# A mixture-of-experts slot table from the six chosen keys of each token, in place of digit one-hots over all 64 experts

## The chip, the core and the metric

The kernel runs on one core of one Trainium2 chip. The metric is the device time of one execution in microseconds (us), the median over several executions; smaller is better.

## The reference

Eight batches of 512 tokens with 256 features pass through a linear-attention block and then a routed feed-forward block, both with a layer norm ahead and behind and a residual sum. The part that the change touches is the routing:

```python
scores = softmax(xf @ gate_w.T)                 # 4096 tokens, 64 experts
gate_vals, idx = top_k(scores, 6)               # six experts per token
pos = cumsum(onehot(idx))[own expert] - 1       # how many earlier choices took this expert
buf = full((64, 128), N); buf[idx, pos] = token # slots: 128 rows per expert, choices past 128 are dropped
xe = xpad[buf]                                  # rows of each expert, gathered by slot
ye = silu(xe @ w1) * (xe @ w3) @ w2             # per expert
routed = sum over a token's six choices of gate_val * ye[expert, pos]
```

The kernel needs, for each of 64 experts and 128 positions, the number of the token that sits there: the slot table, 128 partitions (position) by 64 columns (expert).

## The kernel before, in words

**Stages.** Block i is 512 tokens: four tiles of 128 partitions. Ten steps run a pipeline over the eight blocks: step i does the projections of block i, the attention output of block i-1 and the router and shared expert of block b = i-2. Steps 3 to 6 are a loop, 0 to 2 and 7 to 9 are written out (step 7 is called deferred, 8 flush, 9 final). Then 64 experts follow, each with a gather, two products and a scatter, and at last the sum and norm of the output. Every engine runs its own instruction list in program order; semaphores join them.

**Router of a block.** VectorE (DVE) takes the softmax of the logits (L970 to L983, with ScalarE (ACT) for the exponential), the eight largest values (L987, `max`), marks the six chosen ones by `match_replace` (L991) and writes `sel`, a 0/1 table of 128 tokens by 4 tiles by 64 experts (L995). `penalty` (L996) is N for every expert that was not chosen. TensorE (PE) counts earlier choices with triangular and all-one matrices (`positions`, L1338 to L1341). DVE adds counts and penalty into `posi` (L1041), an integer position for every one of the 256 (tile, expert) columns, and then adds the block's choices to `taken` (L1044, L1046).

**Digit one-hots.** `posi` is split into a low digit of 8 and a high digit of 16 (L1064, L1065) and cast to 16-bit floats (L1066, L1067). `onehots` (L935) compares the digits with counted constants for all 64 experts: per tile one 128x512 compare (L940), one 128x1024 compare (L941), and one multiplication by the token's code (L945). PE multiplies the two one-hots in 32 small matmuls, eight experts at a time (`queue_table`, L1183), into a 128x512 table which DVE adds up over the blocks (`add_table`, L881).

**The end of the routing.** In the final step the 128x512 table holds every expert's codes in 8 lane groups; `slot_operands` (L1009) masks and spreads them, 8 matmuls (L1411) bring them into 128x64 form, and `index` (L854) makes the row numbers for gather and scatter. GpSimd (POOL) waits for this index, and also for the DMA of the last block's token rows (`dma_rows`, L448), ahead of the first gather (L455).

**Order around the change on DVE.** In a loop step the last stretch is: third hidden chunk, `taken`, digits, statistics of the attention output (L786, `output_stats`), the mask of the key-value product (L1031), the one-hots, statistics of the residual (L786, `residual_stats`). Behind `output_stats` POOL computes an inverse root and a shift (L370, L378), ACT normalises (L520), POOL adds into the residual in two halves (L438), and `residual_stats` needs both halves. Behind `residual_stats` POOL again computes root and shift, ACT writes the normed rows (L520 in `rows_for_experts`), and PE transposes them (`rows_T`, L1199, through the helper at L1148) for the router of the next step.

**SyncE (SP) near the end.** It waits until ACT has copied the seventh block's shared-expert result (`act_z`), sends it out (L282), issues the weights of experts 4 to 7 in eight DMAs (L276, L277) and only then the last block's token rows (L298).

Of the kernel before, what the change touches and what calls it, by code (L numbers as in the profile page):

```python
# [25 lines left out]
P = 128  # L26
# [12 lines left out]
HI, LO = 16, 8  # L39
GE = P // HI  # L40
G = E // GE
# [10 lines left out]
def build(nc, x, wq, wk, wv, wu, wo, gate_w, w13, w2, sw13, sw2, out):  # L52
    ctx = ExitStack()
    with ctx:  # L54
# [21 lines left out]
        onehot_hi = sb("onehot_hi", [P, T, G, HI, GE], F16)  # L76
        onehot_lo = sb("onehot_lo", [P, T, LO, E], F16)
# [4 lines left out]
        iota_hi = sb("iota_hi", [P, G, HI, GE], F16)  # L82
        iota_lo = sb("iota_lo", [P, LO, E], F16)
        token_code = sb("token_code", [P, B, T])
        slot_dump = sb("slot_dump", [P, 1])
        own_hi = sb("own_hi", [P, HI])
        own = sb("own", [P, GE])
        neg_half = sb("neg_half", [P, T * H])
        table = sb("table", [P, G, LO, GE])
# [43 lines left out]
        slot_codes = un.rearrange("p t d -> p (t d)").rearrange("p (g h l) -> p g h l", g=G, h=HI)  # L133
        logit, penalty = (a.take(T, E) for _ in range(2))
# [5 lines left out]
        posi, lo_i, hi_i = (sb(n, [P, T, E], I32) for n in ("posi", "lo_i", "hi_i"))  # L140
        lo_h, hi_h = sb("lo_h", [P, T, E], F16), sb("hi_h", [P, T, E], F16)
# [11 lines left out]
        for room in range(WB):  # L153
# [27 lines left out]
            dve_slots pe_code dve_index  # L181
# [162 lines left out]
        def _(pool):  # L344
# [7 lines left out]
            pool.memset(table[:, :, :, :], 0.0)  # L352
# [28 lines left out]
            pool.iota(iota_hi[:, :, :, :], pattern=[[0, G], [1, HI], [0, GE]], base=0, channel_multiplier=0, allow_small_or_imprecise_dtypes=True)  # L381
            pool.iota(iota_lo[:, :, :], pattern=[[1, LO], [0, E]], base=0, channel_multiplier=0, allow_small_or_imprecise_dtypes=True)
# [373 lines left out]
        def _(dve):  # L756
# [42 lines left out]
            nc.vector.tensor_reduce(own[:, :], ident[:, :].rearrange("p (h e) -> p e h", e=GE), AX.X, ALU.add)  # L799
            nc.vector.tensor_reduce(own_hi[:, :], ident[:, :].rearrange("p (h e) -> p h e", e=GE), AX.X, ALU.add)  # L800
# [15 lines left out]
            PER_N, PER_Q, PER_R = 2, 5 + 10, 14  # L816
            MOVED = {B - 1: 11 - 2 - 1, B: 2 + 2 - 11 - 1, B + 1: 1}
            SLOTS = 2 + 4
# [35 lines left out]
            def index(ch):  # L854

                dve.wait_ge(S["pe_code"], 1)
                cd = bank[0][:, 0:E]
# [9 lines left out]
            def body(i):  # L867
# [636 lines left out]
```

## Time and profile before

| | us |
|---|---|
| median of 3 executions | 632.36 (631.71 to 636.21) |
| the profiled execution's own time | 632.24 |
| its span, first to last instruction | 630.5 |
| PE busy in the span | 482.1 (76%) |
| DVE busy | 348.2 (55%) |
| ACT busy | 287.3 (46%) |
| POOL busy | 312.8 (50%) |
| mean granted TensorE clock | 0.922 of full speed |

Times in the trace count from the start of the span. A row of the timeline gives start, duration, engine, line, operation, output and input, and in brackets how long the engine idled ahead of it and for whom.

### The profile page before, as it was taken

Reading aid. Unit: us, or ns where it says so; the run is one execution under the profiler, and the core shown is the slowest. Engines: PE = TensorE matmul, PEld = TensorE weight load, DVE = VectorE, ACT = ScalarE, POOL = GpSimd, SP = SyncE. Lnnn points to the kernel's source line nnn. Section 1 sums busy time; section 2 is a strip of 40 time slices with the busy share of each in tenths; the row PEclk is TensorE's granted clock in tenths of the full one; section 3 lists DMA queues with packets and bytes.
Section 4 is the critical chain, followed back from the end, with each engine's and each line's share of the span. In section 5 each row is a group of like instructions: output and inputs, shape, how many; then the busy total and the mean of one; then the engine's idle time right before and its main releaser. Section 6 shows DMA issues by size and latency. Waiting matters only on the chain. (4 is left out here: it accounts for less than half of the span.)

```text
span 630.5 us, 9837 instructions
## 1 busy us (share of the span) xinstructions
PE 482.1 (76%) x2976; PEld 388.3 (62%) x2976; DVE 348.2 (55%) x1003; ACT 287.3 (46%) x658; POOL 312.8 (50%) x295
## 2 busy tenths in 40 slices
PE   2988998998989989894859398789888888792000
PEld 2777787887978879784747275456555555561000
DVE  5365898898988989779799501101101110110895
ACT  6464546545465554634442144334444443451243
POOL 4123243242432324225240357878777787774586
PEclk9999999999999999998888799989989998996555
DMA  9900100111001010014201649999999999977794
GB/s 299 373 35 1 43 2 35 43 34 42 0 33 42 33 42 0 34 43 126 73 19 49 195 119 269 262 258 265 254 243 275 251 276 245 273 159 136 233 321 158
DMA packets 60858, 88.14 MB, mean 140 GB/s; under 512 B 5426, under 2 KB 44308, under 8 KB 60820
## 3 DMA queue, kind: packets, MB, share of 16 engines
q1 hardware_dynamic: 48532, 68.79, 34.4%
q0 software_dynamic: 12288, 18.88, 14.9%
q8 instruction: 18, 0.29, 0.2%
q14 instruction: 20, 0.16, 0.1%
HBM read 61.18 MB, written 26.48 MB: 139 GB/s over the span
## 5 line engine op out<-in xcount | busy, mean ns | idle before, releaser
L1096 DVE TENSOR_TENSOR work<-work,bank 128x176 f32<-128x176 f32 x64 | 21.6, 338 | 189.2 <-ACT work L716 189.2
L463 POOL DMA_INDIRECT sums<-work,scatter_rows x64 | 101.6, 1587 | 32.7 <-ACT work L729 11.6
L370 POOL TENSOR_TENSOR small<-small,neg_half 128x4 f32<-128x4 f32 (+1 forms) x40 | 42.4, 1059 | 104.2 <-DVE small L792 88.7
L1434 PE MATMUL bank<-work 128*128 128x352 f32 x256 | 91.2, 481 | 0.0
L390 POOL TENSOR_TENSOR hT_lo<-work,hT_hi 128x512 fp32r<-128x512 f32 (+1 forms) x24 | 31.7, 1324 | 91.9 <-ACT hT_hi L506 91.9
L455 POOL DMA_INDIRECT work<-token_rows,gather_rows x64 | 63.4, 990 | 27.9 <-issue 27.0
L1452 PE MATMUL bank<-work 88*128 88x256 f32 x256 | 67.9, 389 | 0.0
L1424 PE MATMUL bank<-ident,work 128*128 128x128 f32 x128 | 27.4, 296 | 38.4 <-DMA work<-token_rows,gather_rows 38.4
L1148 PE MATMUL bank<-ident,work 128*128 128x128 f32 x192 | 28.6, 296 | 34.3 <-ACT work L520 18.2
L1434 PEld LDWEIGHTS bank<-work 128*128 128x128 f32 x256 | 45.5, 198 | 14.6 <-issue 1.7
L1424 PEld LDWEIGHTS bank<-ident,work 128*128 128x128 f32 x128 | 15.3, 145 | 55.4 <-DMA work<-token_rows,gather_rows 45.1
L1452 PEld LDWEIGHTS bank<-work 88*128 88x128 f32 x256 | 45.3, 197 | 4.1 <-issue 0.2
L1148 PEld LDWEIGHTS bank<-ident,work 128*128 128x128 f32 x192 | 22.8, 151 | 39.3 <-issue 16.9
L729 ACT ACTIVATE work<-bank,work 128x256 f32<-128x256 f32 x64 | 30.4, 474 | 33.0 <-PE bank L1452 29.9
L1139 PE MATMUL bank<-w_hi,xT_hi 128*128 128x256 f32 (+1 forms) x128 | 44.1, 344 | 0.6 <-ACT work L590 0.6
L716 ACT ACTIVATE work<-bank 128x176 f32<-128x176 f32 x64 | 20.3, 318 | 50.8 <-PE bank L1434 50.8
L1140 PE MATMUL bank<-w_lo,xT_hi 128*128 128x256 f32 (+1 forms) x128 | 43.0, 336 | 0.0
L1141 PE MATMUL bank<-w_hi,xT_lo 128*128 128x256 f32 (+1 forms) x128 | 43.0, 336 | 0.0
L1139 PE MATMUL bank<-x2T_hi,s_hi 128*128 128x512 f32 (+1 forms) x96 | 39.8, 415 | 0.7 <-ACT work L548 0.7
L710 ACT ACTIVATE work<-bank 128x256 f32<-128x256 f32 x64 | 24.3, 380 | 32.2 <-PE bank L1424 32.2
L1141 PE MATMUL bank<-x2T_hi,s_lo 128*128 128x512 f32 (+1 forms) x96 | 38.3, 399 | 0.0
L1140 PE MATMUL bank<-x2T_lo,s_hi 128*128 128x512 f32 (+1 forms) x96 | 38.2, 398 | 0.0
(153 smaller groups left out, 1259.9 us busy)
## 6 DMA issues: line engine op xcount, KB each, us to landing
work<-w SPq DMA_DIRECT2D x64, 352.0 KB, 4.9
work<-w SPq DMA_DIRECT2D x64, 192.0 KB, 5.1
work<-sums SPq DMA_DIRECT2D x32, 256.0 KB, 4.1
token_rows<-work SPq DMA_DIRECT2D x8, 640.0 KB, 3.2
sums<-work SPq DMA_DIRECT2D x1, 4224.0 KB, 17.3
resid<-x SPq DMA_DIRECT2D x8, 512.0 KB, 8.8
sums<-work SPq DMA_DIRECT2D x8, 512.0 KB, 2.9
result<-work SPq DMA_DIRECT2D x16, 256.0 KB, 2.9
```

Of the source, the lines that this page charges most:

```text
L370: pool.tensor_tensor(out_, in_, neg_half[:, 0:in_.shape[1]], ALU.pow).then_inc(S[done], 1)
L390: pool.tensor_tensor(hT_lo[0:w, j, :], hT[0:w, j, :], hT_hi[0:w, j, :].bitcast(F32), ALU.subtract).then_inc(S["pool_hT"], 1)
L455: pool.indirect_dma_start(out=xe[:, e % XS, :], out_offset=None, in_=rows, in_offset=bass.IndirectOffsetOnAxis(ap=gather_rows[:, e:e + 1], ...
L463: pool.indirect_dma_start(out=sums[e % NS], out_offset=bass.IndirectOffsetOnAxis(ap=scatter_rows[:, e:e + 1], axis=0), in_=ye[:, e % YS, : ...
L729: nc.scalar.activation(ye[:, e % YS], bank[6 + e % 2][:, 0:D], ACT.Copy, scale=xe[:, e % XS, D + e:D + e + 1]).then_inc(S["act_ye"], 1)
L1139: nc.tensor.matmul(out_, ah, bh, start=first, stop=False)
L1140: nc.tensor.matmul(out_, ah, bl, start=False, stop=False)
L1141: last = nc.tensor.matmul(out_, al, bh, start=False, stop=last_)
L1148: last = nc.tensor.transpose(bank[banks[c_]][:, tile_of(t)], src[:, t, c_ * P:(c_ + 1) * P], ident[:, :])
L1424: last = nc.tensor.transpose(bank[e % 2][:, c_ * P:(c_ + 1) * P], xe[:, e % XS, c_ * P:(c_ + 1) * P], ident[:, :])
L1434: last = nc.tensor.matmul(bank[2 + e % 2][:, 0:2 * F], xeT[:, e % 2, c_, :], w13_sb[slot][:, c_, :], start=(c_ == 0), stop=(c_ == K - 1))
L1452: last = nc.tensor.matmul(bank[6 + e % 2][:, 0:D], hidT[0:FH, e % 2, c_, :], w2_sb[slot][0:FH, c_, :], start=(c_ == 0), stop=(c_ == 1))
```

## The change

The table is built from the six chosen experts of each token alone. `positions` gains one matmul per tile that adds 4096 x (expert + 1) to every count (`expert_base`), and one multiplication by `sel` turns this into a key for each chosen expert and zero for the others; `penalty` goes. `choices` takes the eight largest keys per tile (the first six are the chosen ones), makes integers of them and splits them into position (low 12 bits) and expert; both are written twice, side by side, as 16-bit floats. `onehots` compares them with 128 positions and 64 experts, one compare each for all 24 (tile, choice) columns. 24 matmuls give the 128x64 table directly, so `slot_operands`, its 8 matmuls and the constants `own` and `own_hi` go, and `index` reads the table itself. In the flush step the one-hots, which stood in two halves ahead of and behind `output_lo`, stand behind it in one piece.

```diff
@@ DVE, set-up @@
-            nc.vector.tensor_reduce(own[:, :], ident[:, :].rearrange("p (h e) -> p e h", e=GE), AX.X, ALU.add)
-            nc.vector.tensor_reduce(own_hi[:, :], ident[:, :].rearrange("p (h e) -> p h e", e=GE), AX.X, ALU.add)
@@ DVE, index @@
-                dve.wait_ge(S["pe_code"], 1)
-                cd = bank[0][:, 0:E]
+                dve.wait_ge(S["dve_table"], B)
+                cd = table[:, :]
@@ DVE, add_table @@
-                    tb = table[:, :].rearrange("p g l e -> p (g l e)")
-                    nc.vector.tensor_tensor(tb, tb, bank[bank_][:, :], ALU.add).then_inc(S["dve_table"], 1)
+                    nc.vector.tensor_tensor(table[:, :], table[:, :], bank[bank_][:, 0:E], ALU.add).then_inc(S["dve_table"], 1)
@@ DVE, one-hots @@
-                    for t in tiles_:
-                        nc.vector.tensor_tensor(onehot_lo[:, t], lo_h[:, t:t + 1, :].to_broadcast([P, LO, E]), iota_lo[:, :, :], ALU.is_equal)
-                        last = nc.vector.tensor_tensor(onehot_hi[:, t], hi_h[:, t].rearrange("p (g o e) -> p g o e", g=G, o=1).to_broadcast([P, G, HI, GE]), iota_hi[:, :, :, :], ALU.is_equal)
-                    ch.link(last)
+                def choices():
+                    for t in range(T):
+                        last = nc.vector.max(key8[:, t, :], keys[:, t, :])
+                    ch.link_apart(last)
+                    ch.link(nc.vector.tensor_copy(key_i[:, :].rearrange("p (t j) -> p t j", t=T), key8[:, :, 0:TOPK]))
+                    nc.vector.tensor_scalar(pos_i[:, :], key_i[:, :], CHOICE - 1, None, ALU.bitwise_and)
+                    ch.link(nc.vector.tensor_scalar(e_i[:, :], key_i[:, :], CHOICE.bit_length() - 1, None, ALU.logical_shift_right))
+                    nc.vector.tensor_copy(pos_h[:, :, :], pos_i[:, :].rearrange("p (j o) -> p j o", o=1).to_broadcast([P, J, 2]))
+                    ch.link(nc.vector.tensor_copy(e_h[:, :, :], e_i[:, :].rearrange("p (j o) -> p j o", o=1).to_broadcast([P, J, 2])))
+                def onehots(b_):
+                    def matches(out_, numbers, counted):
+                        n = counted.shape[1] // 2
+                        return nc.vector.tensor_tensor(out_.rearrange("p j (n q) -> p j n q", q=2),
+                                                       numbers.rearrange("p j (o q) -> p j o q", o=1).to_broadcast([P, J, n, 2]),
+                                                       counted.rearrange("p (o n q) -> p o n q", o=1, q=2).to_broadcast([P, J, n, 2]), ALU.is_equal)
+                    ch.link_apart(matches(onehot_e[:, :, :], e_h[:, :, :], iota_e[:, :]))
+                    matches(onehot_pos[:, :, :], pos_h[:, :, :], iota_pos[:, :])
@@ DVE, flush step @@
                     output()
-                    onehots(b - 1, (0, 1))
                     output_lo()
-                    onehots(b - 1, (2, 3))
+                    onehots(b - 1)
                     output_stats()
@@ DVE, keys @@
-                    ch.link(nc.vector.tensor_scalar(penalty, replaced[:, :, 0:E], 0.0, float(N), ALU.is_ge, ALU.mult))
-                    nc.vector.tensor_tensor(posi[:, :, :], bank[2][:, 0:T * E].rearrange("p (t e) -> p t e", t=T), penalty, ALU.add).then_inc(S["dve_pos"], 1)
+                    nc.vector.tensor_tensor(keys, bank[2][:, 0:T * E].rearrange("p (t e) -> p t e", t=T), sel[:, :, :], ALU.mult).then_inc(S["dve_pos"], 1)
@@ PE @@
-                    for g in range(G):
-                        for t in range(T):
-                            last = nc.tensor.matmul(bank[bank_][:, g * LO * GE:(g + 1) * LO * GE],
-                                                    onehot_hi[:, t, g].rearrange("p h e -> p (h e)"), onehot_lo[:, t, :, g * GE:(g + 1) * GE],
-                                                    start=(t == 0), stop=(t == T - 1))
+                    for j in range(J):
+                        last = nc.tensor.matmul(bank[bank_][:, 0:E], onehot_pos[:, j, :], onehot_e[:, j, :], start=(j == 0), stop=(j == J - 1))
                         nc.tensor.matmul(at_, before[:, :], sel[:, t, :], start=True, stop=False)
+                        nc.tensor.matmul(at_, ones[0:1, :], expert_base[:, t, :], start=False, stop=False)
-                    pe.wait_ge(S["dve_slots"], 1)
-                    for g in range(G):
-                        last = nc.tensor.matmul(bank[0][:, g * GE:(g + 1) * GE], slot_codes[:, g].rearrange("p h l -> p (h l)"), own[:, :], start=True, stop=True)
```

DVE's list at the end of a loop step before, from the digits to the first pair of compares (`work` and `small` are shared scratch buffers, `bank` is PSUM):

```order
L1064 TENSOR_SCALAR lo_i<-posi 128x256
L1065 TENSOR_SCALAR hi_i<-posi 128x256
L1066 CAST lo_h<-lo_i 128x256
L1067 CAST hi_h<-hi_i 128x256
L786 BN_STATS small<-bank 128x6 x4
L789 BN_AGGR small<-small 128x2 x4
L791 TENSOR_SCALAR small<-small 128x4
L792 TENSOR_SCALAR small<-small 128x4
L1031 TENSOR_TENSOR work<-bank,block_mask 128x256
L940 TENSOR_TENSOR onehot_lo<-lo_h,iota_lo 128x512
L941 TENSOR_TENSOR onehot_hi<-hi_h,iota_hi 128x1024
```

The last pair stands four times, and four multiplications (L945) follow. The same place now (line numbers of the changed file):

```order
L936 CAST key_i<-key 128x24
L937 TENSOR_SCALAR pos_i<-key_i 128x24
L938 TENSOR_SCALAR e_i<-key_i 128x24
L939 CAST pos_h<-pos_i 128x48
L940 CAST e_h<-e_i 128x48
L785 BN_STATS small<-bank 128x6 x4
L788 BN_AGGR small<-small 128x2 x4
L790 TENSOR_SCALAR small<-small 128x4
L791 TENSOR_SCALAR small<-small 128x4
L1027 TENSOR_TENSOR work<-bank,block_mask 128x256
L946 TENSOR_TENSOR onehot_e<-e_h,iota_e 128x1536
L946 TENSOR_TENSOR onehot_pos<-pos_h,iota_pos 128x3072
```

Four `max` instructions stand ahead of it and four 128x384 multiplications behind. Nothing moved past the statistics; four instructions on 256 columns became nine on 24 or 48 (the `max` on 64), and eight compares became two.

DVE's list at the end of the routing before, in the final step, from the multiplications by the token's code to the index:

```order
L945 TENSOR_SCALAR onehot_lo<-onehot_lo,token_code 128x512 x4
L932 SCALAR_TENSOR_TENSOR work<-work,bank 128x512
L933 SCALAR_TENSOR_TENSOR work<-work,bank 128x512
L881 TENSOR_TENSOR table<-table,bank 128x512
L1015 TENSOR_TENSOR work<-table,own 128x512
L1018 TENSOR_REDUCE work<-work 128x64
L1019 TENSOR_TENSOR work<-work,own_hi 128x1024
L859 TENSOR_SCALAR work<-bank 128x64
```

And now:

```order
L957 TENSOR_SCALAR onehot_e<-onehot_e,token_code 128x384 x4
L928 SCALAR_TENSOR_TENSOR work<-work,bank 128x512
L929 SCALAR_TENSOR_TENSOR work<-work,bank 128x512
L877 TENSOR_TENSOR table<-table,bank 128x64
L856 TENSOR_SCALAR work<-table 128x64
```

The index follows the table's addition at once; three large instructions on DVE, and between them and the index eight matmuls on PE, are gone.

## Rows read from the trace of the kernel before

**Rows 1.** Windows, one loop step: stretch, length, busy us (x instructions) per engine.
```profile
143.00:183.00 40.00, 37.18 (x277) 32.74 (x278) 35.42 (x103) 21.84 (x48) 13.57 (x12) 1.00 0.08 29
```

**Rows 2.** Waits of PE, 60 to 290 us: total us, times, longest.
```profile
PE bank L1148 <- ACT work L520: 7.8, 6, 1.6
PE bank L1229 <- DVE x2T_lo L763: 2.9, 6, 1.3
PE bank L1148 <- DVE posi L1041: 2.8, 5, 0.6
```

**Rows 3.** Timeline of PE, from a loop step's rows_T on.
```profile
182.70 1.09 PE L1148 MATMUL bank<-ident,work 128*128 128x128 f32 x8 [1.59 <-ACT work L520]
183.63 1.10 PE L1188 MATMUL bank<-onehot_lo,onehot_hi 128*128 128x64 f16 x32
```

**Rows 4.** Timeline of DVE, from the digits to the residual statistics.
```profile
165.15 1.36 DVE L1065 TENSOR_SCALAR hi_i<-posi 128x256 int32<-128x256 int32 x1
...
169.51 0.41 DVE L940 TENSOR_TENSOR onehot_lo<-lo_h,iota_lo 128x512 f16<-128x512 f16 x1
169.84 0.68 DVE L941 TENSOR_TENSOR onehot_hi<-hi_h,iota_hi 128x1024 f16<-128x1024 f16 x1
...
172.32 1.51 DVE L940 TENSOR_TENSOR onehot_lo<-lo_h,iota_lo 128x512 f16<-128x512 f16 x1
...
175.69 1.14 DVE L945 TENSOR_SCALAR onehot_lo<-onehot_lo,token_code 128x512 f16<-128x512 f16 x4 [0.16 <-DVE onehot_hi L941]
176.75 1.40 DVE L786 BATCH_NORM_STATS2 small<-resid 128x6 f32 x4
```

**Rows 5.** Timeline of POOL beside it: shift, and the two residual halves.
```profile
170.49 0.42 POOL L378 TENSOR_TENSOR small<-small 128x4 f32<-128x4 f32 x1
172.16 2.82 POOL L438 TENSOR_TENSOR resid<-resid,work 128x512 f32 x2 [1.25 <-ACT work L520]
```

**Rows 6.** Groups by form on DVE: busy us, mean ns, idle before.
```profile
L902 DVE TENSOR_TENSOR work<-work 128x1024 f32<-128x1024 f32 x8 | 9.8, 1223 | 0.0
...
L987 DVE MAX8 small<-small 128x8 f32<-128x66 f32 x32 | 4.9, 215 | 0.0
...
L971 DVE TENSOR_TENSOR work<-bank,small 128x256 f32<-128x256 f32 x8 | 3.4, 425 | 0.3
```

**Rows 7.** Timeline of ACT and DVE in the flush step, around output_lo.
```profile
298.72 0.60 ACT L506 ACTIVATE oT_hi<-bank 128x512 fp32r<-128x512 f32 x1 [0.17 <-PE bank L1148]
...
299.10 1.28 DVE L763 TENSOR_TENSOR oT_lo<-bank,oT_hi 128x512 fp32r<-128x512 f32 x2
```

**Rows 8.** Timeline of POOL, DVE and PE, flush to final step.
```profile
319.62 1.26 POOL L390 TENSOR_TENSOR hT_lo<-work,hT_hi 128x512 fp32r<-128x512 f32 x1 [2.89 <-ACT hT_hi L506]
...
319.69 1.28 DVE L1046 TENSOR_TENSOR taken<-taken,small 128x64 bf16<-128x64 bf16 x1
...
328.09 3.03 DVE L945 TENSOR_SCALAR onehot_lo<-onehot_lo,token_code 128x512 f16<-128x512 f16 x4
...
321.07 1.94 PE L1148 MATMUL bank<-ident,work 128*128 128x128 f32 x8 [3.22 <-issue]
```

**Rows 9.** Timeline at the end of the routing: SP's DMA issues.
```profile
343.07 0.40 SPq L282 DMA_DIRECT2D sums<-work  x1
...
347.99 0.40 SPq L298 DMA_DIRECT2D token_rows<-work  x1
```

**Rows 10.** Line L298, all eight issues.
```profile
DMA to landing us min/median/max: 3.2/3.2/8.8
```

**Rows 11.** Timeline: the index on DVE, and POOL's first gather.
```profile
353.37 0.23 DVE L859 TENSOR_SCALAR work<-bank 128x64 f32<-128x64 f32 x1 [2.04 <-PE bank L1411]
...
354.61 0.28 DVE L865 SCALAR_TENSOR_TENSOR scatter_rows<-work,slot_dump,small 128x64 uint32<-128x64 f32 x1
...
357.69 1.20 POOL L455 DMA_INDIRECT work<-token_rows,gather_rows  x1 [8.89 <-issue]
```

**Rows 12.** Timeline of POOL at the start: the first shift.
```profile
7.57 0.54 POOL L378 TENSOR_TENSOR small<-small 128x4 f32<-128x4 f32 x1
```

More of the change, by code:

```diff
@@ L75, in build @@
         hT_hi, hT_lo = sb("hT_hi", [P, 3, L], F32R), sb("hT_lo", [P, 3, L], F32R)
-        onehot_hi = sb("onehot_hi", [P, T, G, HI, GE], F16)
-        onehot_lo = sb("onehot_lo", [P, T, LO, E], F16)
+        onehot_pos = sb("onehot_pos", [P, J, P], F16)
+        onehot_e = sb("onehot_e", [P, J, E], F16)
         ident = sb("ident", [P, P])
@@ L81, in build @@
         ones = sb("ones", [P, P], BF16)
-        iota_hi = sb("iota_hi", [P, G, HI, GE], F16)
-        iota_lo = sb("iota_lo", [P, LO, E], F16)
+        iota_pos = sb("iota_pos", [P, P], F16)
+        iota_e = sb("iota_e", [P, E], F16)
+        expert_base = sb("expert_base", [1, T, E], BF16)
         token_code = sb("token_code", [P, B, T])
         slot_dump = sb("slot_dump", [P, 1])
-        own_hi = sb("own_hi", [P, HI])
-        own = sb("own", [P, GE])
         neg_half = sb("neg_half", [P, T * H])
-        table = sb("table", [P, G, LO, GE])
+        table = sb("table", [P, E])
         taken = sb("taken", [P, E], BF16)
@@ L132, in build @@
         x2T = y_sb.rearrange("p t d -> p (t d)").rearrange("p (k l) -> p k l", k=K)
-        slot_codes = un.rearrange("p t d -> p (t d)").rearrange("p (g h l) -> p g h l", g=G, h=HI)
-        logit, penalty = (a.take(T, E) for _ in range(2))
+        logit, keys = (a.take(T, E) for _ in range(2))
         xg = a.take(T, ROW)
@@ L139, in build @@
         assert a.at <= WORK
-        posi, lo_i, hi_i = (sb(n, [P, T, E], I32) for n in ("posi", "lo_i", "hi_i"))
-        lo_h, hi_h = sb("lo_h", [P, T, E], F16), sb("hi_h", [P, T, E], F16)
+        key8 = sb("key8", [P, T, 8])
+        key_i, pos_i, e_i = (sb(n, [P, J], I32) for n in ("key_i", "pos_i", "e_i"))
+        pos_h, e_h = sb("pos_h", [P, J, 2], F16), sb("e_h", [P, J, 2], F16)
         sel = sb("sel", [P, T, E], BF16)
@@ L351, in _ @@
             pool.memset(taken[:, :], 0.0)
-            pool.memset(table[:, :, :, :], 0.0)
+            pool.memset(table[:, :], 0.0)
             pool.memset(padded[:, :, E:E + 2], 2.0).then_inc(S["pool_const"], 1)
@@ L943, in onehots @@
+                    matches(onehot_pos[:, :, :], pos_h[:, :, :], iota_pos[:, :])
                     code_b = at(token_code, b_)
-                    for t in tiles_:
-                        last = nc.vector.tensor_scalar(onehot_lo[:, t], onehot_lo[:, t], code_b[:, t:t + 1], None, ALU.mult)
-                    if tiles_[-1] == T - 1:
-                        last.then_inc(S["dve_onehot"], 1)
+                    for t in range(T):
+                        of_t = onehot_e[:, t * TOPK:(t + 1) * TOPK, :]
+                        last = nc.vector.tensor_scalar(of_t, of_t, code_b[:, t:t + 1], None, ALU.mult)
@@ L949, in body @@
+                    last.then_inc(S["dve_onehot"], 1)
                 if flush:
@@ L1063, in body @@
                         chosen_before()
-                    nc.vector.tensor_scalar(lo_i[:, :, :], posi[:, :, :], LO - 1, None, ALU.bitwise_and)
-                    ch.link(nc.vector.tensor_scalar(hi_i[:, :, :], posi[:, :, :], LO.bit_length() - 1, None, ALU.logical_shift_right))
-                    nc.vector.tensor_copy(lo_h[:, :, :], lo_i[:, :, :])
-                    ch.link(nc.vector.tensor_copy(hi_h[:, :, :], hi_i[:, :, :]))
+                    choices()
                     if final:
```

36 lines of the change are left out of this document (13 added, 23 removed).

## The prediction

> **What bounds the kernel now.** I read the windows by stage first, then PE's waits, then the timelines around the waits. In a loop step PE is busy 37.18 of 40 us and DVE 35.42 [rows 1]: two engines near their limit, so what counts is where PE stands still. Over the attention stage PE waits 7.8 us for the normed rows of rows_T, 2.9 us for x2T_lo and 2.8 us for `posi` [rows 2]. In one step that is 1.59 us ahead of rows_T [rows 3], about 0.56 for `posi` (2.8 over five) and some 0.3 for x2T_lo.
>
> The 1.59 us are the end of a chain through four engines: output_stats, POOL's root and shift, ACT's normalisation, POOL's two residual halves, residual_stats, root, shift, ACT's rows, rows_T. The one-hots stand on DVE ahead of residual_stats, and the chain also passes POOL while they run. There the two engines shut each other out: the 128x512 compare takes 0.41 us at 169.51 and 1.51 us at 172.32 [rows 4], where POOL's L438 began at 172.16 [rows 5]; POOL's shift took 0.42 us at 170.49, in the midst of the compares [rows 5]. So an instruction of one waits until one of the other has ended.
>
> At the end of the routing a second chain runs. DVE waits 2.04 us for L1411 and ends the index at 354.61 + 0.28 = 354.89 [rows 11]. But the first gather starts at 357.69, and it also needs the last token rows. SP issues those at 347.99, behind the eight weight loads, and the slowest of its eight such DMAs took 8.8 us [rows 9, 10]; I take that for this one: 347.99 + 8.8 = 356.8. The rows, not the index, are late. The queue ahead of them starts with the z rows at 343.07 [rows 9], which wait for PE.
>
> **The change, part by part**, against the profiled execution (632.24 us: a span of 630.5 and 1.74 around it; the median shown is 0.12 above).
>
> *Penalty, keys and matmuls in a step.* `penalty` and its link go, about 0.5 us on DVE (an instruction of 0.29 and its round trip; bounds 0.2 and 0.5), and so `posi`'s successor comes 0.5 sooner and PE's 0.56 shrinks to nearly nothing. 32 table matmuls in 1.10 us are about 0.03 each [rows 3]: eight fewer give 0.25 back, four one-row ones in `positions` cost 0.12 if they cost the same (bounds nothing and 0.4). What PE does with the 0.5: the hidden chunk ahead of the digits waits for PE, so that part of DVE moves with it. I take 0.45 a step.
>
> *Choices for digits.* Before, four instructions on 256 columns, of which hi_i stood 1.36 us because POOL held it up [rows 4]. Now four `max` (0.215 us each [rows 6], at most 0.86 for four) and five tiny ones, about 0.2 each with two more links. The wait for POOL stays: the first cast meets the same POOL instruction. Net +0.1 us a step; bounds -0.4 (no meeting) and +0.6.
>
> *One-hots.* Old: the pair of 0.41 and 0.68 four times and multiplications of 1.14 in all, stretched to 176.75 - 169.51 = 7.24 us by the two residual halves [rows 4]. New compares: 512 more columns cost 0.68 - 0.41 = 0.27 us [rows 4], so 1536 columns take 0.95 and 3072 take 1.75, and the multiplications about 1.05. The source that repeats a pair is not in the trace. Its lower bound is this rate; its upper bound is one column at a time as L902 goes, 1.223 us for 1024 [rows 6], 1.8 and 3.6 us. I take the lower: the destination and types are those of the old compares, and L971, which reads one value again and again, runs 256 columns in 425 ns [rows 6], no slower than its like.
>
> The Trainium skill (Vector Engine (DVE) Microarchitecture Reference, section 5.1) says that a compare of 16-bit operands takes two elements a tick if the innermost run of each is at least two with step one; the repeated pair just meets that. Its section 5.2 speaks against: a port reads at full rate only in runs of two adjacent 4-byte words, 1.73 ns a column instead of 1.054 where one source hops, and a pair is one word. By the first the sum stays as it is; by the second, as an estimate from that page, the compares would take 1.6 times as long.
>
> Now the port. The compares start at 169.51. onehot_e ends near 170.46, its link lets POOL's shift (170.49) through, onehot_pos runs to about 172.4. ACT's rows come as before, so POOL's first half starts at 172.4 instead of 172.16 and ends near 173.65 (half of 2.82 is 1.4 with a meeting, 1.25 without); one multiplication, the second half to 175.2, the other three to 176.0. residual_stats starts at 176.0 instead of 176.75: 0.7 us. If the shift misses its gap, it and all behind it wait for onehot_pos, and the gain is 0.5. DVE alone saves over a microsecond, but POOL's halves are late next: less work for DVE does not bring them much sooner.
>
> So a step is shorter by 0.45 - 0.1 + 0.7, about 1.0 us (0.7 to 1.25). This holds in the five periods from one rows_T to the next that have one-hots between them (PE waits six times, the first of them short): 5.0 us.
>
> *Flush.* oT_lo (299.10, two of 0.64) had stood behind half the one-hots although ACT's second half ended at 298.72 + 0.60 = 299.32 [rows 7]. Now DVE is free for it: the second copy starts at 299.36 instead of about 299.75, 0.4 us sooner, and PE's output product with it. All one-hots then fit ahead of output_stats, which waits for that product.
>
> *Flush to final.* `taken` started at 319.69, just behind POOL's 319.62, and so stood 1.28 us; PE began rows_T at 321.07 when it ended [rows 8]. Without penalty DVE is 0.3 us ahead of POOL here and should slip in. That brings PE 1.3 us, of which the multiplications, held up to 3.03 us by POOL at 328.09 [rows 8], give some back, as they meet POOL again. I take 0.8; bounds 0 and 1.4.
>
> *End of routing.* The one-hots' last part, L1015 to L1019 and L1411 go: the index comes some 6 us sooner (353.37 less the table's addition near 347.2). Cover: the DMA of the token rows at 356.8. Value 0, at most 357.69 - 356.8 = 0.9 us if POOL's start-up had hung on the index. All that the gathers gain is what PE's earlier work moves the z rows at 343.07. The four extra matmuls stand ahead of it: +0.1.
>
> *Start.* Two reductions on DVE ahead of the weights' low parts go. Their successors read two SBUF tensors like L902 and come 0.5 us sooner, on top of POOL's first root, whose shift already stood 0.54 us [rows 12]. I take +0.4 us; bounds 0 and 0.7. The table's clearing and the shorter constants lie off the path.
>
> Sum: 0.4 - 5.0 - 0.4 - 0.8 + 0.1 + 0 = -5.7 us, 626.5 us by the profiled execution and 626.6 on the median.
>
> **Rivals.**
>
> *The repeated pair runs slow* (slower than before). The compares take up to 1.8 and 3.6 us; then onehot_e holds up POOL's shift by 0.9 us and onehot_pos the first half by 2.4, and residual_stats starts near 178.4: 1.65 later, less 0.35, is +1.3 us in each of five periods. In flush the one-hots end about 1 us behind the product, and 1 us more is lost in the final step. 0.4 + 6.5 + 1.0 + 1.0, about +9, 641 us. It decides from about 3.4 us for onehot_pos and onehot_e together up (0.7 more than taken), where the 0.7 a step is gone. For: the form is new to this trace. Against: L971 [rows 6]. The Trainium skill (the same page, section 5.2) is this rival at about half its price.
>
> *POOL takes it all back.* The shift misses its gap in every step, choices cost 0.5 and the race at 319.69 is lost: 0.45 - 0.5 + 0.5 a step, 2.3 us in five periods, less flush 0.4, plus 0.4 + 0.1: about 630.2 us. For: gaps of 0.1 us decide both races. Against: the same pattern should win or lose alike each time.
>
> *The shortened end pays.* If the gather hung on the index and not on the token rows, up to 6 us more, 620.6. Against: POOL waits for `dma_rows` in the program, and 347.99 + 8.8 lies past the index.
>
> **How the numbers follow.** Forecast (625 to 628) 0.55; POOL takes it back 0.20; slow pair 0.14; the end pays, or every meeting with POOL falls well, 0.11. A measurement tells about 1% (6.3 us) from no change. Faster by more than 1%, below 626.0: the last case and half of the forecast's lower part, 0.11 + 0.24 = 0.35. Slower by more than 1%, above 638.7: 0.12, most of the slow pair. The rest, 0.53, is within 1%; the forecast's own -5.7 lies just inside. Range 622 to 633.5: it leaves out most of the slow pair and the end's full price.
>
> **What would show it.** Right: onehot_e near 0.95 and onehot_pos near 1.75 us; PE's wait for `posi`'s successor near 0; its wait ahead of rows_T still about 1 us; rows_T to rows_T about 38.4 instead of 39.4 us; the index far ahead of the first gather, and that gather still some 14.6 us behind the z rows. Wrong: a compare over 2.5 us; a rows_T wait that is gone (then POOL's halves were not the limit); a first gather that follows the index.

## The result, and the profile after

| | before | after |
|---|---|---|
| median, us | 633.6 (18 runs, 629.8 to 638.7) | 628.4 (18 runs, 624.3 to 632.5) |
| ratio after / before | | 0.9911, 95% interval 0.9887 to 0.9935 |
| the profiled execution's own time, us | 632.24 | 629.89 |
| its span, us | 630.5 | 628.0 |

Two executions ran in a slower state, one of 1717.3 us in run 3 and one of 634.84 us in run 5, and are left out of the ratios.

The change is 0.9% faster, 5.6 us by the ratio (4.1 to 7.2), where 5.7 had been forecast. The sum came out; its parts did not. Five marks on the way show it (each is the start of the row named; the last column adds up the prediction's terms to there):

| mark | before | after | difference | predicted by then |
|---|---|---|---|---|
| PE's first logits | 68.70 | 69.92 | +1.22 | +0.4 |
| logits of the step before flush, five periods on | 265.10 | 258.71 | -6.39 | -4.6 |
| logits of the flush step | 306.84 | 301.51 | -5.33 | -5.0 |
| logits of the final step | 326.34 | 321.31 | -5.03 | -5.8 |
| z rows on SP (the result of the seventh block's shared expert), and 14.6 us on the first gather | 343.07 | 339.47 | -3.60 | -5.7 |

The five periods gave 7.6 us instead of 5.0, and from there to the z rows 2.8 us were lost where 1.1 more should have come. Behind the first gather there is no difference clear of the spread: gather to end of span is 272.8 us before, 273.9 after, and between 270 and 279 over all the profiles of this study. So the single profiled pair says -3.6, less than the ratio. The two profiled executions lie 1.4 us below and 1.5 us above the medians of their kernels; which part of the program this comes from (0.5 to 3.6 us over the interval) is not accounted for.

A loop step on the whole (window as in [rows 1]):

```profile
143.00:183.00 40.00, 39.15 (x299) 34.60 (x294) 33.79 (x99) 22.71 (x49) 14.67 (x13) 1.00 0.08 29
```

PE is busy 39.15 of 40 us instead of 37.18; DVE fell from 35.42 to 33.79. One engine is the bound now. PE's waits over the attention stage (as in [rows 2]):

```profile
PE bank L1218 <- DVE x2T_lo L762: 4.1, 6, 1.3
PE bank L1140 <- ACT work L519: 0.3, 2, 0.2
```

Of 7.8 us for the normed rows 0.3 are left, the 2.8 us for `posi` are gone, and the wait for x2T_lo grew from 2.9 to 4.1. DVE's stretch in one step, with the two rows of POOL that belong to it (as in [rows 4, 5]):

```profile
163.98 0.61 DVE L936 CAST key_i<-key 128x24 int32<-128x24 f32 x1
...
167.26 0.16 DVE L791 TENSOR_SCALAR small<-small 128x4 f32<-128x4 f32 x1
...
167.66 0.95 DVE L946 TENSOR_TENSOR onehot_e<-e_h,iota_e 128x1536 f16<-128x1536 f16 x1
168.72 1.76 DVE L946 TENSOR_TENSOR onehot_pos<-pos_h,iota_pos 128x3072 f16<-128x3072 f16 x1
170.39 3.08 DVE L957 TENSOR_SCALAR onehot_e<-onehot_e,token_code 128x384 f16<-128x384 f16 x4
173.40 0.74 DVE L785 BATCH_NORM_STATS2 small<-resid 128x6 f32 x2
...
168.65 0.20 POOL L376 TENSOR_TENSOR small<-small 128x4 f32<-128x4 f32 x1
170.10 2.79 POOL L437 TENSOR_TENSOR resid<-resid,work 128x512 f32 x2 [1.25 <-ACT work L519]
```

The compares take 0.95 and 1.76 us as forecast, and POOL's shift slips into the gap at 168.65 as forecast. From the first compare to residual_stats it is 173.40 - 167.66 = 5.74 us, before 7.24; 6.5 had been forecast.

PE's `positions` in the changed kernel, the first rows of one of eight alike:

```profile
154.40 0.20 PE L1329 MATMUL bank<-sel,before 128*128 128x64 bf16 x1
154.53 0.20 PE L1330 MATMUL bank<-expert_base,ones 1*128 1x64 bf16 x1
154.66 0.20 PE L1333 MATMUL bank<-taken,ones 128*128 128x64 bf16 x1
154.70 0.19 PE L1329 MATMUL bank<-sel,before 128*128 128x64 bf16 x1
154.83 0.20 PE L1330 MATMUL bank<-expert_base,ones 1*128 1x64 bf16 x1
```

Read the starts: between matmuls of 128 rows 0.03 to 0.04 us, ahead of and behind each one-row matmul about 0.13. From the first start of `positions` to the last it is 1.33 us, before 0.38.

The end of the routing (as in [rows 9, 11]):

```profile
339.47 0.40 SPq L280 DMA_DIRECT2D sums<-work  x1
...
344.56 0.40 SPq L296 DMA_DIRECT2D token_rows<-work  x1
...
345.87 0.28 DVE L862 SCALAR_TENSOR_TENSOR scatter_rows<-work,slot_dump,small 128x64 uint32<-128x64 f32 x1
...
354.12 1.20 POOL L454 DMA_INDIRECT work<-token_rows,gather_rows  x1 [8.96 <-issue]
...
357.41 0.66 PE L1411 MATMUL bank<-ident,work 128*128 128x128 f32 x2 [11.30 <-DMA work<-token_rows,gather_rows]
```

The index ends at 346.15, 8.7 us sooner than before, and the first gather starts 8 us behind it, 14.65 us behind the z rows (14.62 before). The token rows landed at 353.17, before at 356.74: in both kernels the gather starts 0.95 us behind them.

### The profile page after: what moved, and what is told of

Read it like the earlier page. It is cut to its first block and busy times, and to the rows that moved or that the text cites. A ratio compares the mean times of both kernels' runs of the same rounds, so it can differ in the third digit from the quotient of the medians.

```text
span 628.0 us, 9740 instructions
## 1 busy us (share of the span) xinstructions
PE 486.2 (77%) x2928; PEld 392.1 (62%) x2928; DVE 327.7 (52%) x982; ACT 286.2 (46%) x658; POOL 307.3 (49%) x296
```

## The experiments

Each time stands beside runs of the kernel before on the same chip; ratios are to that. "The step" is logits to logits in the loop: 39.37 us before, 37.72 in the changed kernel.

**1. Full rows for expert_base.**

```diff
-        expert_base = sb("expert_base", [1, T, E], BF16)
+        expert_base = sb("expert_base", [P, T, E], BF16)
...
-            pool.iota(expert_base[:, :, :], pattern=[[0, T], [CHOICE, E]], base=CHOICE, ...)
+            pool.iota(expert_base[:, :, :], pattern=[[0, T], [CHOICE // P, E]], base=CHOICE // P, ...)
...
-                        nc.tensor.matmul(at_, ones[0:1, :], expert_base[:, t, :], ...)
+                        nc.tensor.matmul(at_, ones[:, :], expert_base[:, t, :], ...)
```

> The changed kernel with expert_base on all 128 partitions (32 x (expert + 1) on each, so that the sum over 128 ones is the same number), so that the four matmuls of positions have 128 rows instead of one. Theory A: it is the one-row form that makes positions long (1.32 us from its first matmul to its last in the changed kernel, 0.38 before); then positions takes 0.38 plus four times 0.03, about 0.50 us, some 0.8 us less in each of eight blocks, the wait for the keys in the loop goes, and the whole is 4 to 6.6 us faster than the changed kernel (628.4), the rest being taken by a wait for rows_T that comes back. Rival B: four more matmuls in an accumulation cost this much whatever their rows; positions stays near 1.3 us and the time within 1 us of 628.4.

Measured: 621.7 us, ratio 0.9795 (0.9767 to 0.9823), 7.4 us below the changed kernel by the two ratios, a little more than the 4 to 6.6 of theory A. The same place of `positions`:

```profile
153.09 0.20 PE L1329 MATMUL bank<-sel,before 128*128 128x64 bf16 x1
153.12 0.19 PE L1330 MATMUL bank<-expert_base,ones 128*128 128x64 bf16 x1
153.15 0.19 PE L1333 MATMUL bank<-taken,ones 128*128 128x64 bf16 x1
```

Theory A: it is the one row. `positions` takes 0.51 us instead of 1.33, 0.82 less. The step fell to 37.26, by 0.46 only: not rows_T but the keys take the rest, since PE now waits for them on DVE:

```profile
PE bank L1140 <- DVE work L1037: 0.5, 3, 0.2
```

(The rows list only waits over 0.15 us; the 16 transposes around this wait take 2.31 us instead of 1.95, which is the missing 0.36.) In flush the keys, too, come without a wait, and `taken` wins its race against POOL at 310.02 against 310.16, with 0.23 us; in the changed kernel it lost it at 314.56 against 314.17, with 0.95 us. First run 1, then the changed kernel:

```profile
310.02 0.23 DVE L1042 TENSOR_TENSOR taken<-taken,small 128x64 bf16<-128x64 bf16 x1
...
310.16 1.28 POOL L389 TENSOR_TENSOR hT_lo<-work,hT_hi 128x512 fp32r<-128x512 f32 x1 [2.77 <-ACT hT_hi L505]
```

```profile
314.56 0.95 DVE L1042 TENSOR_TENSOR taken<-taken,small 128x64 bf16<-128x64 bf16 x1
...
314.17 1.26 POOL L389 TENSOR_TENSOR hT_lo<-work,hT_hi 128x512 fp32r<-128x512 f32 x1 [2.77 <-ACT hT_hi L505]
```

Flush to final step is 18.83 us there (19.01 and 18.81 in runs 4 and 10, which have the full rows too), 19.80 in the changed kernel, 19.50 before. The profiled execution of this run (628.13 us) was the slowest of its six. Of the 6.7 us that its profile gains on the changed kernel from the first logits to the z rows, only 2.3 come from the five periods; 1.3 come from the flush step, 1.0 from flush to final, and 2.1 from behind the final logits.

**2. The token rows first on SP.**

```diff
-                    if not ending(i)[1]:
-                        shared_rows_out(b)
-                if ending(i)[0]:
+                    if not ending(i)[0]:
+                        shared_rows_out(B - 2 if ending(i)[1] else b)
+                if ending(i)[1]:
```

> The changed kernel with SyncE's list reordered: the token rows of the last block go out as soon as they are ready, ahead of the z rows of block 6 and of the weights of experts 4 to 7. Theory A: in the changed kernel the token rows alone hold the first gather; then it starts about 1 us behind the index, near 347 instead of 354.1, and the whole is 5 to 7 us faster than the changed kernel, about 622. Rival B: the gather or the experts behind it wait for something else there (the shared expert's last parts, the weight transfers); the first gather moves, but the time stays within 2 us of 628.4.

Measured: 623.8 us, 0.9851 (0.9816 to 0.9887), 3.8 us below the changed kernel. The gather now names the index as what it waited for:

```profile
344.70 0.28 DVE L862 SCALAR_TENSOR_TENSOR scatter_rows<-work,slot_dump,small 128x64 uint32<-128x64 f32 x1
...
345.28 1.20 POOL L454 DMA_INDIRECT work<-token_rows,gather_rows  x1 [1.30 <-DVE scatter_rows L862]
...
351.81 1.09 PE L1411 MATMUL bank<-ident,work 128*128 128x128 f32 x4 [6.86 <-DMA work<-token_rows,gather_rows]
```

The token rows alone had held it: theory A. The gain is under the 5 expected. The gather itself is slower: 6.5 us from its start to PE's first expert work, 3.3 in the changed kernel (354.12 to 357.41); the weights of experts 4 to 7, issued from 338.74 to 342.66, are on the DMA engines beside it. Its data landed at 351.68, 0.3 us behind the last of these eight loads (351.40). It is the same in the two other runs with loads under way at this place: in run 4 the last load landed at 346.40 and the gather at 346.70, in run 10 at 343.96 and 344.32. In the ten other profiles, where the loads are done or nearly done when the gather starts, it takes 3.2 to 3.3 us. So by these landings it is the weight loads that hold the first expert once the token rows are moved; no run moved the loads, so this is not shown. PE's first expert work came 5.6 us sooner, 0.8 of it from an earlier start.

**3. The same in the kernel before.**

> The kernel before with the same reordering of SyncE's list. Theory A (the index follows the rows closely there: it ended at 354.89 and the first gather began at 357.69): the gather can move to about 1 us behind the index, 2 us sooner, so the whole is 1 to 2.5 us faster than before, and the difference between this gain and the one of the changed kernel is what its shorter end is worth once uncovered, 4 to 5 us. Rival B: the index does not limit it there; the same gain as in the changed kernel.

Measured: 633.0 us, 0.9965 (0.9939 to 0.9992), 2.2 us faster than before.

```profile
354.46 0.28 DVE L865 SCALAR_TENSOR_TENSOR scatter_rows<-work,slot_dump,small 128x64 uint32<-128x64 f32 x1
...
355.05 1.20 POOL L455 DMA_INDIRECT work<-token_rows,gather_rows  x1 [6.40 <-DVE scatter_rows L865]
```

There the gather meets the index after 2.6 us. The first gather moves 2.6 us in the kernel before and 8.8 in the changed one, 0.8 of that by an earlier start: the other 5.4 us are the shortened end, which the change made and could not use. Of these, only 2.1 us reach PE: its first expert work moves 2.7 us in the kernel before and 5.6 in the changed one, again with 0.8 by the earlier start, where the gather then runs beside the weight loads. The times agree: the two gains (2.2 and 3.8 us) differ by 1.6 us, not by the 4 to 5 that theory A expected, and lie too close for their intervals. The index as the limit (theory A) is shown by the row; the price that theory A put on the end is not.

**4. Both edits.**

> Full-row expert_base and the early token rows together. If both theories A hold the two gains add, less what the end loses when the index itself comes sooner: about 616 to 619 us, 14 to 17 below the kernel before. If either rival holds it is near the better one of the two single runs.

Measured: 616.4 us, 0.9727 (0.9685 to 0.9769), 2.7% below the kernel before and 1.9% below the changed one. The gains add: 7.4 and 3.8 us make 11.2, and by the ratios the two together gain 11.7.

**5. Penalty put back**, in the changed kernel and then with full rows.

```diff
+        penalty = sb("penalty", [P, T, E])
...
-            PER_N, PER_Q, PER_R = 2, 5 + 10, 15
+            PER_N, PER_Q, PER_R = 2, 5 + 10, 16
...
+                    ch.link(nc.vector.tensor_scalar(penalty[:, :, :], replaced[:, :, 0:E], 0.0, float(N), ALU.is_ge, ALU.mult))
```

> The changed kernel with one instruction more in each step: the old penalty instruction and its link stand again behind sel, and nothing reads what it writes. Theory A: its removal earned next to nothing, because the four one-row matmuls hold the keys up instead (VectorE idles 0.20 us ahead of the keys in a loop step); the step from logits to logits stays within 0.2 us of 37.72 and the whole within 1.5 us of the changed kernel. Rival B, the prediction's own step: its removal earned 0.45 us a step; then the step is near 38.2 and the whole 2 to 3 us slower than the changed kernel.

> Full-row expert_base, and the old penalty instruction and its link behind sel again (nothing reads what it writes). With full rows the step was 37.26 us and PE waited 0.15 to 0.19 us for the keys on VectorE, so the keys' place on VectorE counts again. Theory A: the prediction's 0.45 us for penalty was right as long as positions is short; the step goes from 37.26 to about 37.7, and the whole is 2 to 3.5 us slower than with full rows alone (621.7). Rival B: penalty's removal is worth nothing there either; the step stays within 0.15 us of 37.26.

Measured: 626.9 us, 0.9874 (0.9805 to 0.9943), step 37.72: no difference to the changed kernel, theory A. With full rows 625.3 us, 0.9867 (0.9822 to 0.9912), step 37.66 against 37.26: theory A again, and PE's wait for the keys is back as it was for `posi` in [rows 2]:

```profile
PE bank L1142 <- DVE work L1039: 2.7, 5, 0.6
```

So removing penalty is worth 0.40 us a step, but only where the one-row matmuls do not hold the keys up. The whole is 3.6 us slower than with full rows alone by the medians (4.6 by the ratios), over the 2 to 3.5 expected: five times 0.40 is not all of it. In the flush step `taken` lost its race against POOL again, by 0.07 us (313.69 against 313.62) as in [rows 8], and flush to final step took 20.25 us instead of 18.83.

**6. The compare without pairs.**

```diff
-                        n = counted.shape[1] // 2
-                        return nc.vector.tensor_tensor(out_.rearrange("p j (n q) -> p j n q", q=2), ...
+                        n = counted.shape[1]
+                        return nc.vector.tensor_tensor(out_, numbers[:, :, 0:1].to_broadcast([P, J, n]),
+                                                       counted.rearrange("p (o n) -> p o n", o=1).to_broadcast([P, J, n]), ALU.is_equal)
```

> The changed kernel with compares that read each number by itself again and again, in place of the repeated pair. Theory A: the pair is what gives the rate of the old compares; without it they take 1.8 and 3.6 us instead of 0.95 and 1.76, about 2.7 us more ahead of the residual statistics, the wait ahead of rows_T comes back with 2.7 us less what slack the chain has now (0.3 us or more), and the whole is 8 to 13 us slower than the changed kernel, about 636 to 641: slower than before. Rival B: the compare does not care; the two stay near 0.95 and 1.76 us and the time does not move.

Measured: 644.5 us, 1.0157 (1.0093 to 1.0221): 1.6% slower than before, 16 us above the changed kernel, beyond theory A's 8 to 13.

```profile
L946 DVE TENSOR_TENSOR onehot_pos<-pos_h,iota_pos 128x3072 f16<-128x3072 f16 x8 | 26.9, 3358 | 0.8
...
L946 DVE TENSOR_TENSOR onehot_e<-e_h,iota_e 128x1536 f16<-128x1536 f16 x8 | 14.0, 1750 | 0.1
```

```profile
PE bank L1139 <- ACT work L519: 10.4, 6, 2.1
```

```profile
186.30 1.74 PE L1139 MATMUL bank<-ident,work 128*128 128x128 f32 x8 [2.08 <-ACT work L519]
```

The pair makes the rate: theory A. And of 1.60 + 0.80 = 2.40 us more on DVE, 2.08 come back as a wait ahead of rows_T. Two steps were 40.0 to 40.3 us long, with the granted clock at 1.00 throughout. Three were 40.6 to 40.9 us long, with 0.96 on average: in these the clock fell from 2.4 to 1.2 GHz for a part of the step. In the first of them rows_T began at 186.30, behind a wait of 2.08 us, and the clock fell at 186.58: its eight transposes took 1.74 us instead of the 1.09 of [rows 3]. In the loop steps of the kernel before, where this wait is 1.59 us, the clock stayed at 1.00. The three steps together are about 2 us longer than three like the other two would be, which is a part of the 16. The chain to rows_T follows DVE's compares nearly one for one, with some 0.3 us of slack in the changed kernel.

**7. Eight more table matmuls.**

```diff
+                    for j in range(8):
+                        nc.tensor.matmul(bank[bank_][:, E:2 * E], onehot_pos[:, j, :], onehot_e[:, j, :], start=(j == 0), stop=(j == 7))
```

> The changed kernel with eight matmuls more in each table, into columns that nobody reads, so 32 as before. Theory A: they stand between rows_T and the logits, where PE waits for x2T_lo anyway; the wait shrinks from 0.56 to about 0.3 us, the step stays at 37.72 and the whole within 1 us of the changed kernel: the prediction's 0.25 us a step for eight matmuls fewer was worth nothing. Rival B: the step grows by 0.25 us, the whole by 1.5 to 2 us.

Measured: 628.1 us, 0.9899 (0.9862 to 0.9936), step 37.72. Theory A: the wait shrank and nothing else moved.

```profile
PE bank L1220 <- DVE x2T_lo L762: 2.9, 6, 1.3
```

**8. The two reductions back at the start**, one run, read in the start alone.

> The changed kernel with the two reductions for own and own_hi back at the start (nothing reads them). Read in the start alone: from the first input statistics on VectorE to the first transposes on PE it was 6.16 us before and 6.28 in the changed kernel. Theory A: removing them lets the weights' low part run into POOL's first root (1.40 instead of 1.03 us); with them back the root takes 1.03 again, and the distance is within 0.1 of 6.16. Rival B: run-to-run spread of the start; the distance stays near 6.28 or above, and the root at 1.40. The granted clock rose 6.1 to 6.5 us behind the first transposes before, and 8.65 in the changed kernel; if that too hangs on the reductions, it rises within 6.7 us here.

Measured: the root takes 1.03 us again, but from the first statistics (4.21) to the first transposes (10.62) it is 6.41 us. ACT's rows waited for weights that landed later in this run. Over ten profiles without the reductions this distance is between 6.17 and 6.95 us, so the reductions explain the root and not the distance. The time of this one run is not used. What the expectation calls the clock is the spacing of the 128x512 products, which falls from 0.43 to 0.23 us at some point (16.89 before, 19.26 after, 17.99 here; 16.7 to 19.8 over all); the trace's first record of the granted clock begins within 0.4 us of this point (17.25 before, 19.53 after, 18.30 here), and ahead of it, where a window shows 1.00, there is no record. About 1 us of the late first logits is this. Two profiles without the change had it 6.1 and 6.5 us behind the first transposes, those with it 7.0 to 9.1; here it is 7.4, over the 6.7 expected if it hung on the reductions. Why it differs stays open.

**9. PE kept busy in the final step.**

```diff
+                def keep_busy(n, bank_):
+                    for _ in range(n):
+                        nc.tensor.matmul(bank[bank_][:, 256:512], w_hi[:, 0, 0:P], w_hi[:, 0, 0:256], start=True, stop=True)
...
+                    keep_busy(12, 1)
                     last_table()
...
+                    pe.wait_ge(S["dve_pos"], 2 * b)
+                    keep_busy(12, 2)
                     positions()
```

> The changed kernel with 24 matmuls that nobody reads in two places of the final step where PE stood still: twelve behind the logits (1.95 us idle there, ahead of the table) and twelve behind the hidden chunk ahead of positions (2.53 us idle). Read in the stretch from the end of positions to SyncE's z rows, in which PE computes down(6): 5.25 us before (337.82 to 343.07), 6.73 in the changed kernel (332.74 to 339.47), where the granted clock was 0.69 from 332 to 336. Theory A: the clock is lower there because PE stood still ahead of it; with the added matmuls it stays at 1.00, the stretch is 5.3 us, z rows and first gather come 1.4 us sooner (gather near 352.7), the whole 1 to 1.5 us. Rival B: the clock falls there whatever PE does just ahead; the stretch stays near 6.7 us.

Measured: 627.8 us, 0.9865 (0.982 to 0.991), z rows at 339.50. First the changed kernel, then this one:

```profile
332.00:336.00 4.00, 4.00 (x32) 3.82 (x32) 2.79 (x13) 0.00 (x0) 0.00 (x0) 0.69 0.01 4
```

```profile
332.00:336.00 4.00, 4.00 (x31) 3.82 (x31) 2.76 (x13) 0.00 (x0) 0.00 (x0) 0.66 0.00 0
```

The granted clock drops as before (1.2 in place of 2.4 GHz for part of the stretch), so theory A did not come out. The matmuls did not fill the two places: 0.63 us of idle time were left of 1.95, and 1.12 of 2.53. What a PE without any gap would have got is therefore not shown. But idle time of this size ahead of down(6) (the last product of the seventh block's shared expert) does not settle it either: in the run with full rows and penalty (the second of run 5) PE stood still for 2.53 us there, as in the changed kernel, and the clock stayed at 1.00. The next run shows the same.

**10. The last table ahead of up(1)**, on top of both edits.

```diff
+                    queue_table(b, 0)
                     pe.wait_ge(S["act_z"], 2 * b)
                     up(1)
-                    queue_table(b, 0)
```

> Full-row expert_base and early token rows, and the last block's table on PE ahead of up(1) instead of behind it. With both edits the first gather followed the index by 1.30 us and the index waited 1.94 us for the table on PE. Theory A: the table can start when VectorE's multiplications end, about 3 us sooner, and the table's addition follows the second hidden instruction at once; index and first gather come 1.9 us sooner than with both edits alone, about 614.5 us. Rival B: the shared expert's up(1), now behind the table, is what ends later; the time stays within 0.5 us of 616.4.

Measured: 616.8 us, 0.9712 (0.9677 to 0.9748), not to be told from both edits alone. That is the time of rival B, but by another way: the index ended at 335.65, but POOL was late next: its low part of a hidden chunk (337.80 and 1.30 us) stands ahead of the gather in its list, which began at 339.30:

```profile
337.80 1.30 POOL L389 TENSOR_TENSOR hT_lo<-work,hT_hi 128x512 fp32r<-128x512 f32 x1 [14.31 <-ACT hT_hi L505]
339.30 1.20 POOL L454 DMA_INDIRECT work<-token_rows,gather_rows  x1 [0.19 <-issue]
```

In this run the clock stayed at 1.00 over down(6), with PE idle 2.52 us just ahead of it, in the same program up to there as both edits, where it fell to 0.79 on average. First this run, then both edits:

```profile
325.00:333.00 8.00, 5.32 (x63) 5.15 (x64) 6.92 (x22) 1.68 (x3) 0.00 (x0) 1.00 0.29 102
```

```profile
326.00:334.00 8.00, 6.87 (x55) 6.69 (x56) 6.47 (x21) 1.55 (x3) 0.00 (x0) 0.79 0.17 61
```

From the end of `positions` to the z rows it is 5.1 us where the clock stayed at 1.00 and 6.4 to 6.6 where it fell, over all the profiles. It stayed up in both profiles of the kernel before, and in three of the eleven with the change. So it may be that the change brings the drop; what decides it stays open.

## Why the prediction was right, and where only its sum was

**Compares: right.** 0.95 and 1.76 us, in place of 0.95 and 1.75. The rival of the slow pair is out, and run 6 shows what it would have cost, 16 us instead of the 9 worked out for it. The choice was right, but L971 was no ground for it: L971 reads one 32-bit value again and again and is no slower than its like, while in run 6 the 16-bit compare that does so takes 1.75 us instead of 0.95. The Trainium skill (Vector Engine (DVE) Microarchitecture Reference, section 5.1) asks for an innermost run of at least two with step one for the double rate; the two forms, 0.95 and 1.75 us for the same 1536 columns, agree with it. The prediction's estimate from section 5.2, 1.6 times as long, did not come out: 0.95 and 1.76 us are the rate of the old compares.

**One-hots, -0.7 a step: too small.** The step that failed is the size of what stands behind the compares. The compares ended 2.82 us after they began, as worked out (2.9). What came behind them, two halves and four multiplications, was put at 3.6 us and took 2.92. The sum had a multiplication between the halves; they ran back to back and ended 5.23 us after the first compare began (170.10 + 2.79, less 167.66), where 5.7 had been worked out and 5.47 stood before. So "less work for DVE does not bring them much sooner" held for the halves themselves. But they had not been the limit: before, residual_stats stood 1.77 us behind them, held by DVE's own compares and multiplications, and now it stands 0.51 behind, where the sum left 0.8. So the stretch shortened by 1.5 us, and all of the 1.59 us ahead of rows_T [rows 3] went; the prediction had named a rows_T wait that is gone as what would prove this step wrong. Choices took 2.11 us from `taken` to the statistics, 0.16 less than the digits did, where 0.1 more was forecast.

**Penalty and matmuls, -0.45 a step: zero.** Here the term that was mis-sized is "four one-row ones in positions cost 0.12 if they cost the same (bounds nothing and 0.4)". They cost 0.95 us, eight times as much, outside the bounds. From the start of `positions` to the next hidden chunk, the step gained 0.05 us (3.11 before, 3.06 after): the 0.40 that penalty was indeed worth (run 5, with full rows) was used up. Nor did eight table matmuls fewer give 0.25; they stand ahead of a wait (run 7). Run 1 takes away the 0.13 us on either side of a one-row matmul. The Trainium skill (TensorEngine Tiling (Array Packing), Key Properties) says that changing the tiling mode drains TensorE. That would fit the 0.13 us if a one-row matmul among those of 128 rows is such a change, which no run here shows.

So 1.65 us a step was one cause, the rows_T wait, where the forecast 1.0 had been made of three. Two errors, 1.0 us too little for the chain and 0.4 too much for `positions` and penalty, had opposite signs. (Three of the five periods gave 1.65, the first 1.20 and the last 1.46: 7.6 in all.) That the whole came out at 5.6 us where 5.7 was forecast is luck in good part: 2.6 us more than forecast were gained in the periods, against 0.8 more than forecast lost at the start and 3.9 lost against the sum from there to the z rows. By the marks of the one profiled pair that makes -3.6, and only the medians are back near the forecast.

**Flush, -0.4: the step was right, the stretch was not.** oT_lo did let the output product start sooner, 3.47 us behind output_T instead of 3.82: 0.35 of the 0.4. But the step to the flush logits grew by 1.06 us. The one-row matmuls brought output_T 0.77 us later behind the logits ahead of it (with full rows, run 1, it comes 0.06 sooner than before). And from the product's start to rows_T it took 5.09 us instead of 4.46; the granted clock in that stretch was 0.52 on average (294.56 to 299.65), before 0.61 (300.53 to 304.99). In run 1 the whole step shrank by 0.25; in the two other runs with full rows and no penalty it was 0.33 shorter and 0.07 longer than before.

**Flush to final, -0.8: lost to the same term.** `taken` lost its race by 0.39 us, because the keys waited 0.46 us for the one-row matmuls. With full rows it won, and the stretch is 0.67 us shorter than before; with full rows and penalty (run 5) it lost by 0.07 us, and the stretch is 0.75 longer. So both terms decide the race. Lost race or not, rows_T came 0.12 us sooner behind the flush logits than before; it is behind rows_T that 0.42 us were lost, with the clock at 1.2 GHz for 4.28 us of that stretch, before 3.38.

**Positions ahead of the z rows, +0.1:** 1.4. `positions` took 0.94 us more, and down(6) behind it 1.48 more with the lower clock; 0.99 came back because `positions` began that much sooner behind the final logits.

**End, 0: right.** The token rows held the gather, and run 2 uncovers what they covered. The rival of the shortened end is out as the change stands.

**Start, +0.4:** nothing to 0.8 in the distance to the first transposes over the ten profiles, 0.12 in this one; with a later input and the later change of the products' spacing its first logits were 1.2 late; run 8 does not tie it to the reductions.

## What to carry to other kernels

A new form of a cheap instruction is not bounded by its old form: four matmuls with one row among matmuls with 128 cost eight times what the sum gave them, and one more edit that filled the rows gave back more than the whole change had brought. When a chain shrinks that ends in a wait, ask what the waiting engine does in the meantime: work removed ahead of a wait (the table matmuls) gives nothing, work removed from the waiting chain (the compares) gives all until the wait is gone. And an end that is shortened behind a cover is worth something once the cover is moved: the order of one queue gave another 3.8 us. But look for the next cover behind the first: here, by the landings, it was the weight loads, and of 5.4 us at the gather 2.1 reached PE.

## What had not been expected of the hardware

A one-row matmul between 128-row ones starts 0.13 us behind its forerunner and keeps its successor 0.13 us, where 128-row ones of the same 64 columns follow at 0.03 us; four of them cost 0.82 us more than four with all rows. An indirect gather beside weight transfers took 5.2 to 6.5 us to PE's first use in three profiles, instead of 3.2 to 3.3 in ten, and landed 0.3 to 0.4 us behind the last of these transfers. Between profiles of the same step the granted clock over down(6) stayed at 1.00 or fell to 1.2 GHz for a part of it, with the same 2.5 us of idle time just ahead in either case (2.53 us in the changed kernel, where it fell; 2.53 and 2.52 in the second of run 5 and in run 10, where it did not). Within run 6 the clock fell behind three of five like waits of 1.9 to 2.1 us and not behind the other two.
